# The sum of the exponentials in a recurrent attention step: written to PSUM in place of SBUF

**Profile.** One profiled execution on the slowest core, in us unless ns is written; L12 is line 12 of the kernel. 1 busy time (PEld: TensorE's weight loads), 2 busy tenths in 40 slices (PEclk: granted clock), 3 DMA queues, 4 the chain that ended last, 5 costly groups with the idle time before them and its releaser, 6 DMA issues. The chain is left out here.

```text
span 4435.8 us, 67916 instructions
## 1 busy us (share of the span) xinstructions
PE 3725.5 (84%) x19244; PEld 2085.3 (47%) x19244; DVE 2758.7 (62%) x13500; ACT 2299.3 (52%) x6560; POOL 656.7 (15%) x2307
## 2 busy tenths in 40 slices
PE   7888888888888888888899999678888888888768
PEld 2366666666666666666433334223333333333222
DVE  3457777777777777777534543556666666666534
ACT  5356666666666666666433334135555555555433
POOL 0322222222222222222320000310000000000002
PEclk9999999999999999999999999578888888888879
DMA  0100000000000000000110000011111111111000
GB/s 9 57 1 1 1 1 1 1 1 1 1 1 1 1 1 1 1 1 1 36 38 1 1 1 3 26 64 46 61 48 57 48 62 47 61 47 46 26 27 5
DMA packets 48773, 93.56 MB, mean 21 GB/s; under 512 B 11296, under 2 KB 31792, under 8 KB 48144
## 3 DMA queue, kind: packets, MB, share of 16 engines
q1 hardware_dynamic: 48400, 89.22, 6.2%
HBM read 72.88 MB, written 15.39 MB: 20 GB/s over the span
## 5 line engine op out<-in xcount | busy, mean ns | idle before, releaser
L2249 ACT ACTIVATE t_ex<-ps 128x1024 f32<-128x1024 f32 (+1 forms) x480 | 472.1, 1021 | 574.6 <-PE ps L2196 561.1
L922 PE MATMUL ps<-g_dh,w_p 128*128 128x77 f32 x2032 | 453.0, 304 | 353.1 <-DVE g_dh L1013 353.1
L930 PE MATMUL ps<-g_dh,w_p 128*128 128x128 f32 x4064 | 662.6, 285 | 0.0
L2344 DVE TENSOR_REDUCE t_ncol<-ps 128x1 f32<-128x512 f32 x768 | 486.4, 682 | 155.1 <-PE ps L2169 154.6
L922 PEld LDWEIGHTS ps<-g_dh,w_p 128*128 128x128 f32 x2032 | 302.1, 188 | 547.6 <-DVE g_dh L1013 547.6
L987 DVE SCALAR_TENSOR_TENSOR g_used<-g_encg,g_e 128x77 f32<-128x77 f32 x3072 | 550.0, 229 | 0.0
L930 PEld LDWEIGHTS ps<-g_dh,w_p 128*128 128x128 f32 x4064 | 535.1, 191 | 0.0
L939 PE MATMUL ps<-g_th,g_vrep 128*128 128x77 f32 x2048 | 453.9, 303 | 0.0
L957 ACT ACTIVATE g_th<-ps 128x77 f32<-128x77 f32 x1024 | 242.4, 237 | 384.3 <-PE ps L922 384.3
L934 PE MATMUL ps<-g_dh,g_uhh 128*128 128x129 f32 x2032 | 437.0, 297 | 0.0
L996 DVE TENSOR_REDUCE g_ntop<-ps 128x1 f32<-128x77 f32 x1024 | 243.0, 237 | 248.2 <-PE ps L939 196.8
(11 more groups left out here) (483 smaller groups left out, 5482.3 us busy)
## 6 DMA issues: line engine op xcount, KB each, us to landing
t_qst<-t_turn_q SPq DMA_DIRECT2D x288, 96.0 KB
t_kst<-t_turn_k SPq DMA_DIRECT2D x144, 96.0 KB
t_turn_q<-t_part SPq DMA_DIRECT2D x24, 384.0 KB, 2.5
t_turn_k<-t_part SPq DMA_DIRECT2D x12, 384.0 KB, 3.3
t_wf<-in_t_wf SPq DMA_DIRECT2D x6, 514.5 KB, 5.6
m_experts<-in_experts SPq DMA_DIRECT2D x1, 3072.0 KB, 12.3
t_wa<-in_t_wa SPq DMA_DIRECT2D x6, 448.0 KB, 3.5
t_wx<-in_t_wx SPq DMA_DIRECT2D x6, 448.0 KB, 4.4
```

The lines of the kernel that those rows point to most:

```text
L922: M(att[c], w["att_h"], moved(c, t, S), start=False, stop=True, skip_group_check=True).then_inc(*st.sem("att", c))
L930: return M(gates[c][:, g], w["uh"][:, g * D:(g + 1) * D], moved(c, t, SPAN), start=False, stop=False, skip_group_check=True)
L2249: A(ex[0:kw, slot[pf, c, l, n]], ps[0:kw, at:at + 2], ACT.Exp, scale=SCALE).then_inc(*st.sem(f"{pf}e{n}", c))
L2344: V.tensor_reduce(ncol[:, c, n % TT, n // TT:n // TT + 1], ps[:, at], AX, ALU.max, negate=True)\
```

**Timings so far.**

- time, median of 3 runs: 4440.73 us (4435.77 to 4452.31)
- profiled execution: time, span: 4437.57 us, 4435.8 us
- busy: TensorE, VectorE, ScalarE, GpSimd: 84%, 62%, 52%, 15%
- mean granted clock of TensorE: 0.93 of full speed
- the exponential, starts: from 253.2 to 2134.4 us, 1024 times

**Computes.**

```python
def step(h, x_t):
    score = tanh(concat([h, enc]) @ W_att) @ V_att        # 77 scores per sequence
    attn = softmax(score)
    context = einsum('bs,bsh->bh', attn, enc)
    gz, gr, gh = split(concat([x_t, context]) @ Wi + b, 3)
    rz, rr, rh = split(h @ Uh, 3)
    z, r = sigmoid(gz + rz), sigmoid(gr + rr)
    h_new = z * h + (1 - z) * tanh(gh + r * rh)
    return h_new, h_new
_, outs = lax.scan(step, last_hidden, x)                  # 512 steps
```

**Change tried.** The accumulator of the exponential, one column of float32 for each lane, is no longer a tile in SBUF. It is column 256 of the PSUM bank that holds the lane's attention sums in columns 0 to 76. ScalarE writes it there, and the reciprocal on VectorE reads it there. The instructions, their order and their waits stay.

```diff
-        ntop, esum, sinv = sb("ntop", [P, B]), sb("esum", [P, B]), sb("sinv", [P, B])
+        ntop, sinv = sb("ntop", [P, B]), sb("sinv", [P, B])
...
         att = [ps[:, 4 * c, 0:S] for c in range(B)]
         score = [ps[:, 4 * c + 1, 0:S] for c in range(B)]
+        esum = [ps[:, 4 * c, 2 * P:2 * P + 1] for c in range(B)]
...
-                    A(e[:, c], score[c], ACT.Exp, bias=ntop[:, c:c + 1], accum_out=esum[:, c:c + 1])\
+                    A(e[:, c], score[c], ACT.Exp, bias=ntop[:, c:c + 1], accum_out=esum[c])\
                         .then_inc(*st.sem("exp", c))
...
-                    V.reciprocal(sinv[:, c:c + 1], esum[:, c:c + 1]).then_inc(*st.sem("sinv", c))
+                    V.reciprocal(sinv[:, c:c + 1], esum[c]).then_inc(*st.sem("sinv", c))
```

**Estimate beforehand.** The prediction took the recurrence's chains of waits, 512 steps each, as the bound: 8 ns cost less 32 ns gain is -24 ns per step, -12 us, so 4428 us, range 4405 to 4452.

**After the run.** Run time stayed within half a per cent, down by 0.26%.

| | before | after |
|---|---|---|
| time, median | 4438.82 us, 9 runs (4429.28 to 4452.31) | 4427.45 us, 9 runs (4424.80 to 4431.69) |
| ratio to before, 95% interval | | 0.9974 (0.9963 to 0.9986) |
| span of the profiled execution | 4435.8 us | 4425.7 us |
| first to last start of the exponential | 253.2 to 2134.4: 1881.2 us | 253.7 to 2122.7: 1869.0 us |
| mean granted clock of TensorE | 0.93 | 0.931 |

By the medians the change saves 11.4 us, 0.26%. In the two profiled executions all of it is in the recurrence: between the first and the last exponential they differ by 12.2 us, which is 23.8 ns in each of 512 steps. The rest of the span is 2554.6 us before (4435.8 - 1881.2) and 2556.7 after, 2.1 us apart. TensorE's granted clock in that stretch was 1.00 of full speed (2.4 GHz) in both, so the clock made no part of the difference.

What follows compares the result with a forecast made beforehand.

Steps and rivals of the forecast that it cites:

- The path: In the recurrence, a change between exponential and first weighted sum counts in each of 512 steps; 10 ns are 5.1 us.
- ScalarE's gain: ScalarE's write of the accumulator to PSUM instead of SBUF gets shorter: 32 ns per step likely, 0 to 40 as bounds.
- VectorE's cost: The reciprocal reading PSUM keeps its latency, but what follows starts later: 8 ns per step likely, 0 to 40 as bounds.
- The sum: Cost less gain in the recurrence: 8 - 32 = -24 ns per step, times 512 is -12 us, giving 4428 us.
- The other side: Accumulator's read no shorter and reciprocal holding VectorE 40 ns longer: +20.5 us, 4461 us; slower was given 0.10.

**Why the prediction was right.**

The main cause: ScalarE's read-out of the exponentials' accumulator takes 165 ns when it writes PSUM and 193 ns when it writes SBUF, and this stands on the chain of waits once in each of 512 steps. With the write alone moved to PSUM the kernel took 4424.53 us against 4437.89 before, and the recurrence became 13.2 us shorter; with the read alone moved it became 2.9 us longer. (In both of these VectorE read a constant in place of the sum.) Together -10.3, and the whole change gave -12.2 in the recurrence and -11.4 in the medians (4438.82 to 4427.45 us). The 2 us between them stay open; one execution of each kernel was profiled. Within the whole change the start times close the sum: the reciprocal starts 28 ns sooner behind the start of the read-out, the first weighted sum 5 ns later behind the reciprocal, and the median step is 22 to 24 ns shorter.

- *The path: what lies between the exponential and the first weighted sum counts 512 times.* Right. VectorE stands idle ahead of the reciprocal until ScalarE's accumulator is out (ahead of 1016 of 1024). With the reciprocal made twice, in both lanes, the distance to the first weighted sum grew by 65 ns and the median step by 67; nothing was hidden behind the other lane, and nothing counted twice.
- *ScalarE's gain: 32 ns likely, 0 to 40 as bounds, by the difference between an operation that reads PSUM and one that reads SBUF (236 against 268 ns).* Right, slightly too much: 28 ns. That the size came so near is partly luck. No row showed a write to PSUM, so a pair on the read side stood in for it, and the two are different functions (a square and an exponential). The square alone, on 128x512, took 597 ns out of PSUM and 630 out of SBUF in the trace of the kernel before, so 33 ns on the read side holds; nothing before the runs said that a write gains about as much.
- *VectorE's cost: the reciprocal's latency should stay, and what follows it starts 8 ns later as likely, 0 to 40 as bounds.* Right in the sum, slightly too much: 5 to 6 ns. The latency did not quite stay: the reciprocal takes 168 or 169 ns out of PSUM and 163 out of SBUF. What follows it starts 85 ns after it in place of 80, and the recurrence grew by 5.7 ns per step when only the read was moved. The 40 ns by which the gates' operation, which also reads PSUM, holds VectorE longer than a reciprocal out of SBUF belong nearly all to its form and not to PSUM; the estimate was right to discount them.
- *The sum: -24 ns per step, -12 us, 4428 us.* Measured: -23.8 ns per step in the recurrence, 4427.45 us. The errors of the two terms, 4 and 2 to 3 ns, partly cancel.
- *The other side, 4461 us, if the read-out got no shorter and the reciprocal held VectorE 40 ns longer.* Neither half came.
- Not the cause: the place of the other tiles in SBUF (with the write alone moved they lay as before, and the gain was there) and the sharing of the bank with the attention sums (with a bank of its own the kernel took 4427.12 us).

The Trainium skill (ScalarE: Activation LUTs, the note on PSUM under Step-by-step: what each stage is for) says that PSUM is the lower-latency destination for ScalarE; the trace agrees, for the write of an accumulator, 165 against 193 ns. The skill (Perfetto Trace Analysis, Optimizing Scalar/DVE Operations) gives an access overhead for each instruction of about 93 ns in SBUF and 51 in PSUM for ScalarE, and about 60 and 125 for VectorE. The page calls these times that the engine is busy, puts a profiled latency at about twice, and does not say whether they hold for a read or for a write. Taken as they stand, as an estimate from that page, the change would have been 42 ns of gain and 65 of cost, 23 ns slower in each step, about 4451 us; with the figure for the read-out doubled, as a latency, the gain would be 84 ns and the change 19 ns faster, so the page leaves the sign open. The trace agrees with the direction for both engines and not with the sizes: 28 ns of gain, 5 to 6 of cost. The measurement decides; the cost of reading one PSUM column on VectorE is far below that figure here.

**What to carry to other kernels.**

In a recurrence, follow one lane's chain first: an operation whose end releases the other engine is worth nearly its whole change times the number of steps. Here 28 ns, 14.3 us over 512 steps, became 13.2 us with the write alone moved, although no engine was busy all the time. When a small result passes from ScalarE to VectorE, a spare PSUM column can be the faster place; price the writer's and the reader's side apart, from rows with one operand changed, because they have opposite signs. Read so small a change from the stretch it acts on and from medians of the line and of the step, since the spans outside that stretch differed by up to 15 us between executions.

**What the runs showed of the hardware.**

- ScalarE wrote the accumulator of a 128-row exponential out in 165 ns to a PSUM column and in 193 ns to an SBUF column, over 1024 of each without overlap of the two (at most 173 and at least 192).
- A read of one PSUM column cost VectorE 5 to 6 ns more than one of an SBUF column (163 to 168 or 169 ns; the next operation started after 85 ns and not 80), less than the 8 taken as likely and far less than the 40 held possible.
- The second of two reciprocals in a row, with no wait of its own, took 148 ns where the first took 168, and held VectorE for 65 ns and not 85: the distance after an operation that waited is not the price of one more such operation.
